# Solving only the two 16-row diagonal blocks in lanes, on VectorE, in a chunked linear-attention kernel on one Trainium2 core

## The chip, the cores and the metric

The kernel runs on one core of a Trainium2 chip. The metric is the device time of one execution in microseconds (us). Before the change it is 4899.63 us, the median of three runs (4899.49 to 4907.41).

## What is computed

A layer of 8192 tokens, 512 features and 16 heads of 32 features adds three terms: the input, a quantized matrix product of the normalised input, and an attention with a state `S` of 32x32 per head that every token updates twice:

```
bs1 = k . S ;  S1 = S + a * bs1
S2 = exp(g)[:, None] * S1
bs2 = k . S2 ;  S3 = S2 + a * bs2 + k * v
o = q . S3
```

The outputs `o` of the last third of the tokens alone are used: they are gated, normalised and projected (`out3[:, -N:]` keeps rows 2N to 3N of a tripled sequence).

## The kernel before

`program` runs five stages one after the other, with a barrier between them: `project` twice (projections, norms and decays, for tokens 0 to 4095 and then 4096 to 8191, the second time with q), `chunks`, `chain_states` and `finish`. Everything between stages goes through DRAM scratch tensors. The change touches `chunks` and `chain_states`.

**chunks** cuts the sequence into chunks of 16 tokens. A chunk has 32 micro-steps (two per token), and its effect on the state is a linear map of 32 rows that needs the inverse of a unit lower triangular 32x32 matrix per chunk and head. The work is cut into 16 items (4 quarters of 2048 tokens, each with 4 groups of 4 heads), and an item into 8 pieces of 16 chunks. From item 8 on an item has query terms; they are needed in the maps of items 8 to 15. The body of the loop (`body(i, ...)`) is a pipeline of three: it *makes* item i, *solves* item i-1 and brings *out* the maps of item i-2; two more bodies at the end have nothing to make. Times of an item below are those of the body that makes it: bodies 2 to 9 bring out maps without query terms, 10 to 17 maps with them, and 8 and 9 make query terms but bring out none.

- *make*, per piece: VectorE (`front`, `back`) multiplies keys, gates and decays into row operands, from exponentials by ScalarE (`exponents`); TensorE multiplies them per chunk and head as 32x32 tiles (`products`, L1177); ScalarE copies the products out (`read_products`); VectorE turns operands over with 32x32 transposes and SyncE stores them (`out_right`).
- *lanes*, between two bodies: TensorE transposes the stacked products so that a partition holds one chunk and the free axis holds four 32x32 matrices; VectorE writes them into `tl` (L1151), ScalarE the lower left blocks (L994). Results come back the same way to `ttr` (L985).
- *solve*: GpSimd runs 30 elimination rounds of two chained operations over all 128 lanes (`solve_rounds`, L772 and L774), three or four rounds per piece.
- *out*, per piece and in two halves of eight chunks: SyncE loads the inverse, `lv` and `rec` (`load_left`) once the products of the half before have been made; TensorE forms `Y` (L1188) and from it the maps (L1201 to L1213); ScalarE copies them to `mb`; GpSimd makes a diagonal of decays (L909) that VectorE adds (`finish_maps`, L1099); SyncE stores `mb`.

**chain_states** runs the 512 chunk maps in a row: per step TensorE multiplies 16 maps with 16 states in two parts (L1410), VectorE adds the chunk's own offset to each part (L1364), and the new state feeds the next step. In the last 176 steps TensorE also forms outputs (L1432), to which VectorE adds an offset (L1384).

A wait on a semaphore holds back all that follows on the same engine; each engine and the queue of SyncE (all loads and stores of `chunks`) work strictly in program order.

Of the kernel before, what the change touches and what calls it, by code (L numbers as in the profile page):

```python
# [36 lines left out]
QGW = 1 + CH  # L37
# [5 lines left out]
MBQ = RWQ + 2 * HD  # L43
# [65 lines left out]
def program(nc, x_d, Wq_d, Wk_d, Wv_d, Wf1_d, Wf2_d, Wg_d, Wo1_d, Wo2_d, lnw_d, Wout_d,  # L109
# [6 lines left out]
        qg=(NQ * NG, P, NP, PU * QGW),  # L116
# [530 lines left out]
def chunks(nc, sems, ctx, consts, scratch):  # L647
# [13 lines left out]
    en, ff = sb("en", [P, NS * SUB1]), sb("ff", [P, NS * SUB1])  # L661
# [7 lines left out]
    vm = sb("vm", [P, PT, 2])  # L669
    rec = sb("rec", [P, 2, PU * RWQ])  # L670
    qg = sb("qg", [P, 2, PU * QGW])
# [3 lines left out]
    cst = sb("cstk", [P, UN, CH])  # L675
    ttr = sb("ttr", [P, 2 * NP, RB, MI])
    tl = sb("tl", [P, HG, MI, MI])
    lmask = sb("lmask", [P, CH, CH])
    qmask, cmask = sb("qmask", [P, CH]), sb("cmask", [P, SUB])
    tmpg = sb("tmpg", [P, HG, CH * (CH - 1)])  # L680

    tt = sb("tt", [P, 2, RB, MI])
    ld2 = sb("ld2", [P, 2, RB, 2 * HD])
    rc2 = sb("rc2", [P, 2, RB * RWQ])
    qg2 = sb("qg2", [P, 2, PU * QGW])
    ysb = sb("ysb", [P, 2, RB * RWQ])
# [7 lines left out]
    psD, psC, psY = ps("psD", 2), ps("psC", 1), ps("psY", 1)  # L694
    psM, psB = [ps(f"psM{c}", 1) for c in range(2)], [ps(f"psB{c}", 1) for c in range(2)]
# [32 lines left out]
    ROUNDS = [1 + (MI - 2) * p // NP for p in range(NP + 1)]  # L728
# [33 lines left out]
    def solve_rounds(eng, ch, tmp, h0, h1, first, last):  # L762


        nh = h1 - h0
        tlh = tl[:]
        for r in range(first, last):
            below, left = MI - 1 - r, r
            col = tlh[:, h0:h1, r + 1:MI, r:r + 1].to_broadcast([P, nh, below, left])
            row = tlh[:, h0:h1, r:r + 1, 0:r].to_broadcast([P, nh, below, left])  # L770
            t = tmp[:, 0:nh, 0:below * left].rearrange("p h (b l) -> p h b l", l=left)
            ch.link(eng.tensor_tensor(t, col, row, ALU.mult))  # L772
            acc = tlh[:, h0:h1, r + 1:MI, 0:r]
            ch.link(eng.tensor_tensor(acc, acc, t, ALU.add))  # L774

    def mbv(b, out_q):

        w = MBQ if out_q else MBN
        return mb[:, b, 0:PU * w].rearrange("p (u x) -> p u x", x=w)

    with nc.Block() as block:
        @block.sync
        def _(sp):
# [7 lines left out]
            def out_right(i, p, has_q):  # L791
                j = i * NP + p
                sp.wait_ge(tm_ready, j + 1 + 1)
                settle(sp, passed_sp)
                sp.dma_start(scratch["lv"][bass.ds(i, 1), :, p, :].rearrange("a p x -> p (a x)"),
                             lv[:, p % 2].rearrange("p u m d -> p (u m d)")).then_inc(store1[p % 2], 16)
                gw = PU * QGW if has_q else PU
                sp.dma_start(scratch["qg"][bass.ds(i, 1), :, p, 0:gw].rearrange("a p x -> p (a x)"),
                             qg[:, p % 2, 0:gw]).then_inc(store1[p % 2], 16)
                if has_q:  # L800
# [3 lines left out]
                             rec[:, p % 2]).then_inc(store1[p % 2], 16)  # L804

            def load_left(c, p):
                jo = c * NP + p
                rw = RB * RWQ
                for half in range(2):
                    sp.wait_ge(m_full, 2 * jo + half - 1 + 2)  # L810
                    settle(sp, passed_sp)
                    sp.dma_start(tt[:, half], ttr[:, 2 * p + half]).then_inc(left_in[half], 16)
                    sp.dma_start(ld2[:, half], scratch["lv"][bass.ds(c, 1), :, p, half * RB * 2 * HD:(half + 1) * RB * 2 * HD]
                                 .rearrange("a p x -> p (a x)")).then_inc(left_in[half], 16)
                    sp.dma_start(rc2[:, half], scratch["rec"][bass.ds(c, 1), :, p, half * rw:(half + 1) * rw]
                                 .rearrange("a p x -> p (a x)")).then_inc(left_in[half], 16)
# [16 lines left out]
            def body(i, has_q, make, solve, out, out_q):  # L833
# [3 lines left out]
                if out:  # L837
                    sp.wait_ge(tt_ready, i - 2 + 1 + 1)
# [7 lines left out]
                for p in range(NP):  # L846
# [157 lines left out]
        def _(dve):  # L1004
# [722 lines left out]
```

## Time and profile before

| | us |
|---|---|
| time of the profiled execution | 4902.57 |
| its span, first to last instruction | 4900.8 |
| both `project` stages | 0 to 1130 |
| `chunks` | 1130 to 3982 |
| `chain_states` | 3982 to 4555 |
| `finish` | 4555 to 4901 |
| busy over the span: TensorE, VectorE, ScalarE, GpSimd | 2969, 2990, 1471, 2241 |

In the timeline a row is a start, a length in us, the engine, the line, and what is written and read; in brackets stands how long the engine had been idle and what ended that. An fp32 matmul shows as two rows of the array's work, called passes here, so 64 matmuls show as x128. The clock column is the share of full speed that TensorE was granted.

### The profile page before, as it was taken

The page shows a single profiled execution, that of the slowest core. Times are in us where ns is not written, and L with a number is a line of the kernel's source. Part 1 is how long each engine was busy: PE and PEld are TensorE (multiplying, and loading weights), DVE is VectorE, ACT ScalarE, POOL GpSimd, SP SyncE. Part 2 cuts the span into 40 slices and gives each one's busy share as a digit, 9 for nine tenths or more (in the row PEclk, how much of TensorE's full clock was granted, in tenths as well). Part 3 has the DMA queues.
Part 4 walks back from the last instruction along what each step waited for, and adds up shares of the span by engine and source line. Part 5 has one row for each costly group of instructions (what it writes and reads, how often), then busy time and mean ns, then how long its engine had stood idle before and what let it go on. Part 6 is the DMA issues. An engine that isn't in the chain of part 4 may idle for free. (4 is left out here: it accounts for less than half of the span.)

```text
span 4900.8 us, 261914 instructions
## 1 busy us (share of the span) xinstructions
PE 2969.0 (61%) x116308; PEld 2209.3 (45%) x116324; DVE 2989.7 (61%) x5103; ACT 1471.1 (30%) x2639; POOL 2240.6 (46%) x1352
## 2 busy tenths in 40 slices
PE   6999499992255554555445546546446567667464
PEld 2443244442245444454445445445445555556232
DVE  4544344435877888878977877877875124445333
ACT  3656255451123222232223223223322210000233
POOL 3666265542755666657655654654655500000000
PEclk9999799995566666776677767767777655567677
DMA  2333333223245445454554544544554444557321
GB/s 85 114 105 105 102 108 120 95 96 124 89 139 182 154 166 170 160 182 141 175 170 170 191 155 171 184 165 153 186 173 155 140 157 135 171 186 214 100 68 54
DMA packets 410427, 700.00 MB, mean 143 GB/s; under 512 B 55908, under 2 KB 267792, under 8 KB 410193
## 3 DMA queue, kind: packets, MB, share of 16 engines
q1 hardware_dynamic: 393045, 685.83, 42.3%
q10 hardware_dynamic: 17148, 11.37, 0.8%
q8 instruction: 107, 1.75, 0.2%
q14 instruction: 127, 1.04, 0.1%
HBM read 338.63 MB, written 324.88 MB: 135 GB/s over the span
## 5 line engine op out<-in xcount | busy, mean ns | idle before, releaser
L1177 PE MATMUL c_psD<-c_lqx,c_rr 32*32 32x32 f32 (+1 forms) x16384 | 485.2, 242 | 1230.3 <-DVEq L1067 1214.0
L1177 PEld LDWEIGHTS c_psD<-c_lqx,c_rr 32*32 32x32 f32 x16384 | 449.1, 144 | 1244.4 <-issue 1244.4
L774 POOL TENSOR_TENSOR c_tl<-c_tl,c_tmpg 128x120 f32<-128x120 f32 (+14 forms) x480 | 771.0, 1606 | 37.6
L772 POOL TENSOR_TENSOR c_tmpg<-c_tl 128x120 f32<-128x120 f32 (+14 forms) x480 | 711.4, 1482 | 113.5 <-ACTq L998 85.4
L909 POOL TENSOR_TENSOR c_gi<-c_eye,c_qg 128x512 f32<-128x512 f32 x128 | 142.2, 1111 | 1049.7 <-DMA c_qg<-qg_scr 1039.3
L951 ACT ACTIVATE c_ysb<-c_psY 128x256 f32<-128x256 f32 (+1 forms) x256 | 113.9, 445 | 1251.0 <-PE c_psY L1188 1249.8
L1177 PE MATMUL c_psC<-c_lqx,c_r 32*32 32x16 f32 (+1 forms) x16384 | 475.1, 211 | 5.0 <-issue 5.0
L1177 PEld LDWEIGHTS c_psC<-c_lqx,c_r 32*32 32x32 f32 x16384 | 461.6, 148 | 5.8 <-issue 5.4
L1188 PE MATMUL c_psY<-c_rc,c_tt 32*32 32x32 f32 (+1 forms) x16384 | 289.3, 236 | 87.2 <-DMA c_rc<-rec_scr 62.4
L1188 PEld LDWEIGHTS c_psY<-c_rc,c_tt 32*32 32x32 f32 x16384 | 258.4, 140 | 107.1 <-issue 98.7
L1208 PE MATMUL c_psB<-c_ld,c_ysb 32*32 32x32 f32 x8192 | 285.4, 206 | 25.0 <-issue 25.0
L1201 PE MATMUL c_psM<-c_ysb,c_ld 32*32 32x48 f32 x8192 | 286.5, 221 | 14.6 <-issue 11.2
L1099 DVE TENSOR_TENSOR c_mb<-c_mb,c_gi 128x512 f32<-128x512 f32 x128 | 121.6, 950 | 270.6 <-ACT c_mb L960 172.3
L1210 PE MATMUL c_psB<-c_ld,c_ysb 32*16 32x32 f32 x8192 | 282.9, 199 | 0.0
L1208 PEld LDWEIGHTS c_psB<-c_ld,c_ysb 32*32 32x32 f32 x8192 | 263.9, 113 | 15.4 <-issue 15.4
L1059 DVE TENSOR_TENSOR c_lqx<-c_src,c_dm 128x256 f32<-128x256 f32 x256 | 269.2, 1091 | 0.0
L1210 PEld LDWEIGHTS c_psB<-c_ld,c_ysb 32*16 32x16 f32 x8192 | 246.5, 101 | 12.2 <-issue 12.2
L1201 PEld LDWEIGHTS c_psM<-c_ysb,c_ld 32*32 32x32 f32 x8192 | 236.3, 116 | 23.5 <-issue 19.9
L1410 PE MATMUL s_psP<-s_S,s_m 32*32 32x32 f32 x8192 | 174.2, 238 | 83.7 <-DVE s_S L1364 44.8
L1410 PE MATMUL s_psP<-s_S,s_mo 32*32 32x32 f32 x8192 | 159.0, 226 | 98.6 <-DMA s_mo<-mq_scr 75.1
L1056 DVE TENSOR_TENSOR c_rr<-c_src,c_en 128x512 f32<-128x512 f32 x128 | 153.3, 1197 | 99.2 <-ACT c_he L935 73.0
L1023 DVE TENSOR_TENSOR c_dm<-c_src 128x288 f32<-128x288 f32 x128 | 100.4, 784 | 175.3 <-DMA c_src<-src_scr 101.3
(292 smaller groups left out, 7825.1 us busy)
## 6 DMA issues: line engine op xcount, KB each, us to landing
lv_scr<-c_lv SPq DMA_DIRECT2D x128, 512.0 KB
c_ld<-lv_scr SPq DMA_DIRECT2D x256, 256.0 KB, 3.0
mq_scr<-c_mb SPq DMA_DIRECT2D x64, 896.0 KB, 5.1
s_mo<-mq_scr SPq DMA_DIRECT2D x64, 896.0 KB
rec_scr<-c_rec SPq DMA_DIRECT2D x128, 384.0 KB
c_rc<-rec_scr SPq DMA_DIRECT2D x256, 192.0 KB, 3.0
c_src<-src_scr SPq DMA_DIRECT2D x64, 656.0 KB, 7.2
c_src<-src_scr SPq DMA_DIRECT2D x64, 528.0 KB, 5.5
```

What stands on the lines that cost most here:

```text
L772: ch.link(eng.tensor_tensor(t, col, row, ALU.mult))
L774: ch.link(eng.tensor_tensor(acc, acc, t, ALU.add))
L909: pool.tensor_tensor(gi[:, p % 2], eye[:].unsqueeze(1).to_broadcast([P, PU, HD]), qg2[:, p % 2, 0:PU].unsqueeze(2).to_broadcast([P, PU, HD ...
L1056: dve.tensor_tensor(rr[0][:].rearrange("p u (c s m) -> p (u c) s m", c=2, m=2), kk, nn, ALU.mult)
L1059: dve.tensor_tensor(v2(lq[:, :, c * CH:(c + 1) * CH]), halves(aa, c), halves(ep, c), ALU.mult)
L1099: last = dve.tensor_tensor(m[:, :, 0:HD], m[:, :, 0:HD], gi[:, b], ALU.add)
L1177: last = nc.tensor.matmul(ps[r, o:o + n], rr[k][r, u], lqx[r, u, x:x + n], start=True, stop=True)
L1188: last = nc.tensor.matmul(psY[r, u * yw:(u + 1) * yw], tt[r, half, u], rc2[r, half, u * RWQ:u * RWQ + yw], start=True, stop=True)
L1201: nc.tensor.matmul(psM[half][r, y:y + RWQ], l[r, 0:HD], ysb[r, half, y:y + RWQ], start=True, stop=True)
L1208: nc.tensor.matmul(psB[half][r, u * 2 * HD:u * 2 * HD + HD], ysb[r, half, y:y + HD], l[r, HD:2 * HD], start=True, stop=True)
L1210: last = nc.tensor.matmul(psB[half][h * HD:h * HD + CH, u * 2 * HD + HD:(u + 1) * 2 * HD], ysb[r, half, y + HD:y + RWQ], l[r, HD:2 * HD], ...
L1410: last = nc.tensor.matmul(psP[f][r, (g % NF) * HD:(g % NF + 1) * HD], tile[r, par, g, c * w:c * w + HD], S[r, a, g], start=True, stop=True)
```

## The change

In lanes only the two 16x16 diagonal blocks are inverted, 14 rounds on VectorE in place of 30 on GpSimd. The lower left block is merged by TensorE per piece: a product `G` (L1161 of the new kernel) goes through ScalarE to a second product (L1180), which accumulates onto the diagonal blocks (L1177) to give the inverse. Offsets and decays are no longer added by VectorE: a product with a diagonal (`gq`, L1204) starts the accumulation, and one product 64 columns wide (L1209) gives map and offset at once. In `chain_states` the state is stored with 32 further rows that hold an identity, so that one product of 64 rows adds the offset; VectorE then only copies one part and ScalarE the other.

Cut to its core:

```diff
-MBQ = RWQ + 2 * HD
+MBQ = 2 * RWQ
...
-        qg=(NQ * NG, P, NP, PU * QGW),
+        gq=(NQ * NG, P, NP, PU * RWQ),
+        ct=(NQ * NG, P, NP, PU * CH),
...
-    en, ff = sb("en", [P, NS * SUB1]), sb("ff", [P, NS * SUB1])
+    en, ff = sb("en", [P, 2, NS * SUB1]), sb("ff", [P, 2, NS * SUB1])
...
-    SOLVE_STEPS = 2 * (MI - 2)
+    SOLVE_STEPS = 2 * (CH - 2) + 1
...
+            def load_blocks(c, p):
...
+                sp.wait_ge(t_full, jo + 1)
...
+            def load_maps(c, p, out_q):
...
+                sp.wait_ge(m_full, 2 * jo + 1)
...
+                        solve_rounds(dve, ch, ROUNDS[p], ROUNDS[p + 1])
...
+                                last = nc.tensor.matmul(psY[r, u * CH:(u + 1) * CH], ct2[r, u * CH:u * CH + MI],
+                                                        dc2[r, u * CH:(u + 1) * CH], start=True, stop=True)
...
+                                last = nc.tensor.matmul(psT[r, u * CH:(u + 1) * CH], dt2[r, u], gsb[r, u * CH:(u + 1) * CH],
+                                                        start=False, stop=(u == PU - 1))
...
+                                    last = nc.tensor.matmul(psM[side, x:x + yw], ld2[r, half * RB + u], ysb[r, half, u * yw:(u + 1) * yw],
+                                                            start=False, stop=(u == RB - 1))
...
-                    dve.tensor_tensor(S[:, b, gs], tile[:, par, gs, c * w + b0:c * w + b0 + HD],
-                                      psP[f][:, 0:NF * HD].rearrange("p (g v) -> p g v", v=HD), ALU.add).then_inc(s_done[f], 1)
...
+                dve.tensor_copy(S[:, (c + 1) % 2, parts[F]].rearrange("p g h v -> p (g h v)"), psP[F][:, 0:SW2]).then_inc(s_done[F], 1)
...
+                                last = nc.tensor.matmul(psP[f][side.start:side.start + HD, y:y + HD], tile[side, par, g, x:x + HD],
+                                                        S[side, c % 2, g, h], start=True, stop=True)
```

In the new kernel `r` is the 32 rows of a head, `side` 64 rows or columns: heads 0 and 1 write one bank of `psM`, on different sides, heads 2 and 3 the other; in `chain_states` both sides write one bank. The operands of *out* have one buffer each (`rc2`, `ld2`, `gq2`, `ct2`, `dc2`, `dt2`), loaded a piece at a time. `load_blocks` waits until the inverse of the piece before has been formed, `load_maps` until its maps have. The row operands `en`, `ff` and `vm` have two buffers now.

SyncE in `chunks`, around the loads of one piece without queries, before (`c_tt` is the inverse, `c_ld` and `c_rc` are the stored operands):

```order
L795 DMA lv_scr<-c_lv 128x1024
L798 ISA
L798 DMA qg_scr<-c_qg 128x16
L803 ISA
L803 DMA rec_scr<-c_rec 128x768
L810 ISA
L812 DMA c_tt<-c_ttr 128x256
L813 ISA
L813 DMA c_ld<-lv_scr 128x512
L815 ISA
L815 DMA c_rc<-rec_scr 128x384
```

The same place now (`c_ct`, `c_dc` and `c_dt` are the blocks to be merged, `c_gq` the diagonal with query rows, `mn_scr` the stored maps):

```order
L815 DMA c_ct<-ct_scr 128x256
L816 DMA c_dc<-c_dc 128x256
L817 DMA c_dt<-c_dt 128x512
L822 ISA
L824 ISA
L824 DMA c_rc<-rec_scr 128x768
L825 ISA
L825 DMA c_ld<-lv_scr 128x1024
L826 DMA c_gq<-gq_scr 128x512
L829 REGISTER_ALU
L832 DMA mn_scr<-c_mb 128x1024
```

The loads of a half have become loads of a piece, those of the blocks and of the diagonal are new, and the store of a piece's maps now follows the loads for the next piece directly.

VectorE at the end of a piece in the same loop, before (`c_mb` are the maps that get the decays):

```order
L1079 TENSOR_TENSOR c_qg<-c_ff 128x16
L1081 STREAM_TRANSPOSE c_lv<-c_l 128x16x32
L1082 STREAM_TRANSPOSE c_lv<-c_vm 128x16x32
L1083 STREAM_TRANSPOSE c_rec<-c_re 128x16x32
L74 REGISTER_ALU
L1093 ISA
L1094 REGISTER_ALU
L1099 TENSOR_TENSOR c_mb<-c_mb,c_gi 128x16x32
```

And now, with the first rounds of the solve:

```order
L1068 TENSOR_TENSOR c_gq<-c_eye,c_gam 128x512
L1071 STREAM_TRANSPOSE c_lv<-c_l 128x16x32
L1072 STREAM_TRANSPOSE c_lv<-c_vm 128x16x32
L1073 STREAM_TRANSPOSE c_rec<-c_re 128x16x32
L73 REGISTER_ALU
L1104 ISA
L773 TENSOR_TENSOR c_tmp<-c_tl 128x8x14
L73 ISA
L775 TENSOR_TENSOR c_tl<-c_tl,c_tmp 128x8x14
```

VectorE has lost the addition to the maps and gained the diagonal and, in each of seven pieces, four chained operations; GpSimd has no instruction left in the loop of `chunks`.

TensorE at the end of a piece, before (the first two of the alternating rows of the maps):

```order
L1184 REGISTER_ALU
L1188 MATMUL c_psY<-c_rc,c_tt 32x32 x32
L1204 MATMUL c_psM<-c_ysb,c_ld 32x32 x4
L1213 MATMUL c_psM<-c_ld,c_ysb 32x32 x4
```

And now, from the merge on (the rows of `products` between the two fences are left out):

```order
L1171 REGISTER_ALU
L1177 MATMUL c_psT<-c_dc,c_eye_hi 32x256 x4
L1177 MATMUL c_psT<-c_dc,c_eye_lo 32x256 x4
L1180 MATMUL c_psT<-c_gsb,c_dt 32x16 x64
L1150 MATMUL c_psD<-c_lqx,c_rr 32x48 x4
```

```order
L1150 MATMUL c_psC<-c_lqx,c_r 32x24 x4
L1193 MATMUL c_psY<-c_rc,c_tt 32x32 x64
L1199 ISA
L1204 MATMUL c_psM<-c_gq,c_eye 64x256 x4
L1209 MATMUL c_psM<-c_ysb,c_ld 64x32 x32
```

The merge has come in before the second half of `products`, `Y` is formed for a whole piece behind it, and the maps take half as many products, each 64 columns wide.

## Rows read from the trace of the kernel before

**Rows 1.** Windows: length; busy TensorE, weight loads, VectorE, ScalarE, GpSimd; clock, DMA share, GB/s.

```profile
1547.00:1702.00 155.00, 80.14 (x5208) 75.88 (x5200) 124.64 (x161) 43.53 (x100) 101.29 (x69) 0.68 0.50 164
...
3982.00:4232.00 250.00, 174.37 (x8205) 145.95 (x8209) 112.87 (x514) 0.00 (x0) 0.31 (x1) 0.50 0.47 142
4232.00:4322.00 90.00, 52.92 (x2562) 44.40 (x2559) 34.90 (x160) 0.00 (x0) 0.00 (x0) 0.50 0.60 194
4322.00:4555.00 233.00, 160.22 (x11264) 150.83 (x11264) 117.29 (x528) 0.00 (x0) 0.00 (x0) 0.69 0.64 195
```

**Rows 2.** Page, costliest groups: the solve on GpSimd; a wide product on TensorE.

```profile
L774 POOL TENSOR_TENSOR c_tl<-c_tl,c_tmpg 128x120 f32<-128x120 f32 (+14 forms) x480 | 771.0, 1606 | 37.6
L772 POOL TENSOR_TENSOR c_tmpg<-c_tl 128x120 f32<-128x120 f32 (+14 forms) x480 | 711.4, 1482 | 113.5 <-ACTq L998 85.4
...
L608 PE MATMUL p_psA<-p_xnT,p_wk 128*128 128x512 f32 x256 | 114.6, 606 | 0.0
```

**Rows 3.** Timeline, VectorE: first piece of items 1, 2, 8, 10 and 15.

```profile
1236.05 0.93 DVE L1056 TENSOR_TENSOR c_rr<-c_src,c_en 128x512 f32<-128x512 f32 x1 [1.18 <-ACT c_he L935]
...
1376.63 1.46 DVE L1056 TENSOR_TENSOR c_rr<-c_src,c_en 128x512 f32<-128x512 f32 x1 [1.27 <-ACT c_he L935]
...
2306.31 0.69 DVE L1056 TENSOR_TENSOR c_rr<-c_src,c_en 128x512 f32<-128x512 f32 x1 [1.09 <-ACT c_he L935]
...
2644.00 0.69 DVE L1056 TENSOR_TENSOR c_rr<-c_src,c_en 128x512 f32<-128x512 f32 x1 [1.11 <-ACT c_he L935]
...
3569.00 0.97 DVE L1056 TENSOR_TENSOR c_rr<-c_src,c_en 128x512 f32<-128x512 f32 x1 [0.29 <-DVE c_he L1024]
```

**Rows 4.** Timeline, VectorE in item 0, where GpSimd is idle.

```profile
1167.72 0.69 DVE L1056 TENSOR_TENSOR c_rr<-c_src,c_en 128x512 f32<-128x512 f32 x1 [3.36 <-ACT c_he L935]
...
1169.34 0.42 DVE L1066 TENSOR_TENSOR c_lqx<-c_src,c_ff 128x256 f32<-128x256 f32 x1
1169.90 0.42 DVE L1068 TENSOR_TENSOR c_l<-c_src,c_ff 128x256 f32<-128x256 f32 x1
...
1170.58 0.42 DVE L1070 TENSOR_TENSOR c_re<-c_src,c_he 128x256 f32<-128x256 f32 x1
...
1174.15 0.45 DVE L1024 TENSOR_TENSOR c_he<-c_src 128x288 f32<-128x288 f32 x1
1176.20 0.69 DVE L1056 TENSOR_TENSOR c_rr<-c_src,c_en 128x512 f32<-128x512 f32 x1 [1.59 <-ACT c_he L935]
```

**Rows 5.** Timeline, VectorE and GpSimd side by side in item 5.

```profile
1900.63 2.08 DVE L1070 TENSOR_TENSOR c_re<-c_src,c_he 128x256 f32<-128x256 f32 x1
...
1902.51 2.22 POOL L774 TENSOR_TENSOR c_tl<-c_tl,c_tmpg 128x912 f32<-128x912 f32 x1
```

**Rows 6.** Windows, the busiest 5 us of the transfers in `chunks`; columns as in rows 1.

```profile
1884.00:1889.00 5.00, 1.47 (x128) 1.35 (x128) 3.40 (x3) 1.84 (x5) 4.84 (x3) 1.00 0.96 336
```

**Rows 7.** DMA issues: what moves, queue, count, size, us from issue to landing.

```profile
c_ld<-lv_scr SPq DMA_DIRECT2D x256, 256.0 KB, 3.0
...
c_src<-src_scr SPq DMA_DIRECT2D x64, 528.0 KB, 5.5
```

**Rows 8.** Timeline, TensorE: `Y` at the lower clock; first and last row of 128 map passes.

```profile
1853.87 1.08 PE L1188 MATMUL c_psY<-c_rc,c_tt 32*32 32x32 f32 x64 [0.15 <-issue]
...
2418.33 0.23 PE L1204 MATMUL c_psM<-c_ysb,c_ld 32*32 32x32 f32 x5
...
2419.36 0.24 PE L1213 MATMUL c_psM<-c_ld,c_ysb 32*32 32x32 f32 x6
```

**Rows 9.** Timeline, VectorE: last piece of item 4, first piece of item 5.

```profile
1815.90 1.72 DVE L1056 TENSOR_TENSOR c_rr<-c_src,c_en 128x512 f32<-128x512 f32 x1
...
1847.16 1.32 DVE L1056 TENSOR_TENSOR c_rr<-c_src,c_en 128x512 f32<-128x512 f32 x1 [1.57 <-ACT c_he L935]
```

**Rows 10.** Timeline, VectorE in `chain_states`: the two parts of two steps in a row.

```profile
4100.79 0.50 DVE L1364 TENSOR_TENSOR s_S<-s_m,s_psP 128x64 f32<-128x64 f32 x2 [0.36 <-PE s_psP L1410]
...
4101.65 0.50 DVE L1364 TENSOR_TENSOR s_S<-s_m,s_psP 128x64 f32<-128x64 f32 x2 [0.36 <-PE s_psP L1410]
```

More of the change, by code:

```diff
@@ L803, in out_right @@
                 sp.dma_start(scratch["rec"][bass.ds(i, 1), :, p, :].rearrange("a p x -> p (a x)"),
-                             rec[:, p % 2]).then_inc(store1[p % 2], 16)
-            def load_left(c, p):
+                             rec[:, b]).then_inc(store1[b], 16)
+            def load_blocks(c, p):
                 jo = c * NP + p
[L808 to L816, printed above, removed]
@@ L877, in link @@
                 pool.wait_ge(pool_setup, n[0] + 1)
-            for t in (lqx, rr[1], vm, tl, rec, qg):
+            for t in (lqx, rr[1], vm, tl, tlt, rec, dt, ct2, eye, eye_lo, eye_hi):
                 link(pool.memset(t[:], 0.0))
@@ L969, in body @@
                     if out:
-                        read_y(p, 0)
+                        read_g(p)
+                    if make and p + 1 < NP:
+                        exponents(p + 1)
+                    if out:
+                        read_inverse(p)
                     if make:
@@ L1159, in _ @@
             heads = [slice(h * HD, (h + 1) * HD) for h in range(HG)]
+            sides = [slice(h % 2 * 2 * HD, (h % 2 + 1) * 2 * HD) for h in range(HG)]
             def body(i, has_q, make, solve, out, out_q):
@@ L1179, in products @@
                         return last
-                    def y_products(half):
-                        pe.wait_ge(left_in[half], jo * 48 + 48 + 1)
+                    if out:
+                        pe.wait_ge(merge_in, jo * 48 + 48 + 1)
                         settle(pe, passed_pe)
-                        pe.wait_ge(y_read, jo * 2 + half + 1)
+                        pe.wait_ge(y_read, jo + 1)
                         settle(pe, passed_pe)
-                        for u in range(RB):
+                        for u in range(PU):
@@ L1290, in plain_groups @@
     def plain_groups(eng, body):
-        for q, a, b, _ in plain:
+        for q, a, b in plain:
             with eng.Fori(0, (b - a) // (2 * RN)) as i:
@@ L1301, in mixed_groups @@
             assert (b - a) % (2 * RO) == 0
-            if out or not outputs_only:
-                with eng.Fori(0, (b - a) // (2 * RO)) as i:
-                    for par in range(2):
-                        body(q, i * (2 * RO) + (a + par * RO), i + n0 // 2, i + o0 // 2, par, out)
+            with eng.Fori(0, (b - a) // (2 * RO)) as i:
+                for par in range(2):
+                    body(q, i * (2 * RO) + (a + par * RO), i + n0 // 2, i + o0 // 2, par, out)
             n0 += (b - a) // RO
@@ L1316, in _ @@
             pool.memset(S[:], 0.0).then_inc(zeroed, 1)
+            pool.wait_ge(zeroed, 2 + 1 + 1)
+            for e in range(2):
+                for a in range(2):
+                    rows = S[e * 2 * HD + HD:(e + 1) * 2 * HD, a].rearrange("p g h v -> p (g h) v")
+                    pool.affine_select(out=rows, in_=rows, compare_op=ALU.not_equal, fill=1.0, base=0,
+                                       pattern=[[0, 2 * NG], [-1, HD]], channel_multiplier=1).then_inc(zeroed, 1)
         @block.sync
```

475 lines of the change are left out of this document (233 added, 242 removed).

## Prediction

> **What bounds it now.** I read the stages first, then the spacing of the items in `chunks`, then single operations.
>
> `chunks` takes 2852 of 4901 us, `chain_states` 573: per stage 250, 90 and 233 for 256 plain steps, 80 with query maps and 176 with outputs [rows 1]. The rest does not change and is priced at nothing.
>
> Items begin at the first rows of their first pieces [rows 3]: item 1 lasts 1376.63 - 1236.05 = 140.6 us, items 2 to 7 (2306.31 - 1376.63)/6 = 155, items 8 and 9 168.8, and 10 to 14 (3569.00 - 2644.00)/5 = 185; I take 185 for 15 too. In a typical item of 155 us VectorE is busy 125 and GpSimd 101, TensorE 80 at a granted clock of 0.68, and the DMA engines half [rows 1]. So VectorE looks like the bound, with GpSimd behind it.
>
> But most of VectorE's time is not its own. In item 0, where GpSimd is idle, a product of 256 elements takes 0.42 us, a piece comes every 1176.20 - 1167.72 = 8.5 us, and 1.59 of these are a wait for ScalarE's exponentials [rows 4]. Beside the solve the same line takes 2.08 us, and the next GpSimd operation begins as it ends and takes 2.22 [rows 5]: the two engines take turns. The solve is 771 + 711 = 1482 us of such turns [rows 2]. What limits an item is that alternation, and it goes.
>
> **VectorE after.** Item 0's piece is 1174.60 - 1167.72 = 6.9 us of work [rows 4]. The exponentials have two buffers, so the 1.6 us wait goes; the diagonal of 512 elements adds 0.7 and a dependent step 0.2: 7.8. The solve: 0.69 - 0.42 us for 256 more elements is 1.05 ns an element, 0.07 us are fixed per operation (0.34 from start to start), and a dependent successor starts 0.22 later (1169.34 to 1169.90 against 0.34) [rows 4]. Fourteen rounds over 8 blocks of r(15-r) elements are 4480 elements, twice: 8960 x 1.05 = 9.4 us, plus 28 x 0.29 = 8.1, together 17.5 an item or **2.5 per piece** in seven pieces. So 10.3 a piece; query terms add about 1000 elements in six operations, two dependent: 2.0, so 12.3.
>
> **Transfers after.** Sizes follow from the tiles, as 256 KB for half of `lv` [rows 7]. Before, a plain piece moved 3104 KB. Now it moves 528 `src`, 512 `lv`, 256 `gq`, 128 `ct` and 384 `rec` for making, 512 for the blocks, 1152 for the map operands and 512 maps: 3984 KB, 4.08 MB. Pieces of items 10 to 15 move 4624 KB (3872 before), of 8 and 9 4240. The busiest stretch moved 336 GB/s at a share of 0.96 [rows 6], so 350 at most: **11.7, 13.5 and 12.4 us** a piece, where 50% was used. What was cover becomes a limit.
>
> **TensorE after.** 64 passes of `Y` took (1.08 - 0.24)/63 = 13.3 ns each at the lower clock (0.24 is one pass); 128 map passes came 1.03 us/122 = 8.4 ns apart at the higher [rows 8]. A plain piece now has 256 passes of `products`, 128 each for `G`, the merge, `Y` and maps, 768, and 32 passes 256 wide at eight times that. That is 8.6 us at the higher clock and 13.6 at the lower. I charge the 16-wide passes in full, nothing being shown that is cheaper. With two round trips through ScalarE (`Y` and inverse) of 1.6 us: 10.2 to 15.2. Scaled by columns to 48, pieces of 10 to 15 need 10.5 to 16.6 plus 3.0: 13.5 to 19.6.
>
> These prices assume four products at a time, as now. The row: a pass 512 wide takes 114.6/256 = 0.45 us near the full clock [rows 2], 28 ns per 32 columns, and the 8.4 ns passes [rows 8] overlap at least three deep, though all four row groups write one bank. The Trainium skill ("TensorEngine Tiling (Array Packing)", Gotcha 1: PSUM Pressure) says that different row tiles cannot access the same PSUM bank at once. By that rule the new 64-wide and 64-deep products, which share banks too, would cost twice what I charge; by the row they do not. I go by the row; the other is the last rival.
>
> **A new loop.** The map operands have one buffer: when a piece's maps are made, SyncE issues 1152 KB for the next, which must land (256 KB took 3.0 us and 528 KB 5.5 [rows 7], so about 6), then `Y`, copy and maps follow: 6 + 1.1 + 1 + 2.8 = 11 at the higher clock, 13 at the lower. Behind these loads SyncE waits for ScalarE's copy before it stores the maps, and then for the next inverse: transfers cannot run without gaps.
>
> **Piece and item.** Plain pieces: VectorE 10.3, transfers 11.7, TensorE 10.2 to 15.2, loop 11 to 13. I take 13.0, near the transfers with 1.3 for gaps, since shorter pauses should keep the clock above the lower level. For 8 and 9: 12.3, 12.4, about 10.7 to 15.6, so 14.0. For 10 to 15: 12.3, 13.5, 13.5 to 19.6; 16.0. From the last piece's start to the next item's first there are 31.3 us now [rows 9]. GpSimd's share of it goes, the lower left blocks need no lanes, but `Y` and maps of the last piece now end later and still precede the transposes. I take 30, 30 and 31.
>
> Item 1: 7 x 10.4 + 27 = 100, saves 41. Items 2 to 7: 7 x 13 + 30 = 121, saves 34 x 6 = 204. Items 8 and 9: 128, 41 x 2 = 82. Items 10 to 15: 143, 42 x 6 = 252. Item 0 saves 5, the longer set-up of constants costs as much. The two bodies that only bring out lose the solve but get the loop above: nothing, from -30 to +30. **`chunks` saves 579.**
>
> **chain_states.** A plain step takes 4101.65 - 4100.79 = 0.86 us at the lower clock [rows 10]. Products 64 deep run two at a time instead of four: at 26.7 ns a pass a part's 16 passes take 0.21 longer, and its copy of 128 elements 0.07 longer, so 1.15 at the lower clock; at the higher 0.85. I take 1.0: 256 x 1.0 and the present 30 us of load stalls, +36. The 80 steps stay. Output steps have 64 such passes, 0.85 us at the higher clock, so 1.0 with overhead; with 768 KB of maps per four steps for 896 I put the 1.32 of now [rows 1] at 1.2: -21. Net +15; bounds -40 and +180 (1.15 and 1.85 a step).
>
> **Sum:** 4902.6 - 579 + 15 = 4338.6 for the profiled execution. That execution was 2.9 over the median of the runs: **4336**.
>
> **Rivals.**
> - *Transfers alone set the piece.* For: at 0.96 they ran while TensorE was at full clock [rows 6]. Against: SyncE's waits. 112, 117 and 125.5 us an item save 258 + 104 + 357 + 41 = 760: 4140.
> - *TensorE stays at the lower clock and sets the piece.* For: granted 0.68 in `chunks`, 0.50 in the plain chain [rows 1]. Against: these come with long idle stretches before each burst. 136.5, 139 and 168 us an item save 111 + 60 + 102 + 41 = 314; with the chain as forecast 4600, with its upper bound 4765.
> - *Slower:* products that share a bank do not overlap. Place: maps and chain. Then a plain step at the lower clock has 32 passes of 53 ns, 1.7 us, and takes 2.0, an output step 3.6: 542 + 160 + 634 = 1336 in the chain, +763. Maps at half the rate add 3.4 and 5.1 us to the lower clock's pieces, 18.6 and 24.7, so that items of 160, 163 and 204 us cost 30 - 12 + 114 - 41 = 91 more: 5754. It decides for slower once a chain step averages some 2.2 us; at the higher clock it stays at 1.1 and 1.9, and the time would be 4500. That is the skill's rule above, taken to its end; four groups on one bank at 8.4 ns [rows 8] speak against it.
> - *No change,* if VectorE still shared its turns: GpSimd has no instruction left in the loop.
>
> **Numbers.** Forecast (4200 to 4480) 0.52, transfers alone 0.20, lower clock 0.23, slower 0.04, no change 0.01. From 4090 (the first rival with the chain's gain) to 4680 (the midst of the second) the range holds about 8 in 10. A measurement of this kernel tells some 0.2%, 10 us, from no change: faster 0.95, same 0.01, slower 0.04.
>
> **What would show it.** Right: products of 256 elements on VectorE at 0.42 us throughout; no GpSimd rows in the loop; a DMA share of 0.8 to 0.9; pieces 13 and 16 us apart; chain steps near 1 us. Wrong: VectorE idle half of an item before the first product of a piece; a clock of 0.5 to 0.6 in `chunks` with TensorE busy all through; SyncE waiting over 3 us a piece on the maps; map passes over 20 ns apart.

## The result, and the profile after

The changed kernel takes 5146.37 us (median of four runs, 5106.57 to 5150.69), the kernel before 4903.52 in the same session: a ratio of 1.048, 95% interval 1.042 to 1.053. It is slower by 5%; the forecast was 4336 us. The profiled execution took 5150.69 us with a span of 5149.0; the accounts below go by that span and the 4900.8 of before.

The page of the changed kernel: busy times, the queues, four of the costliest groups.

```profile
PE 3623.6 (70%) x128340; PEld 2695.0 (52%) x128356; DVE 2117.2 (41%) x4607; ACT 1681.7 (33%) x3023; POOL 628.4 (12%) x288
...
q8 instruction: 335, 5.49, 0.5%
...
L1161 PE MATMUL c_psY<-c_dc,c_ct 32*32 32x16 f32 x16384 | 219.3, 198 | 358.0 <-issue 230.1
...
L1161 PEld LDWEIGHTS c_psY<-c_dc,c_ct 32*32 32x32 f32 x16384 | 206.7, 133 | 374.9 <-issue 373.9
...
L1010 DVE TENSOR_TENSOR c_dm<-c_src 128x288 f32<-128x288 f32 x128 | 58.6, 458 | 589.7 <-DMA c_src<-src_scr 527.1
...
L1409 PE MATMUL s_psP<-s_S,s_mo 64*32 64x32 f32 x8192 | 214.9, 205 | 109.1 <-ACT s_S L1330 71.9
```

VectorE and GpSimd did what was expected of them: 2117 and 628 us busy where 2990 and 2241 had been. TensorE's row holds the surprise: ahead of `G` (L1161) it stood still for 358 us, most of it for "issue", that is for nothing the profile names. And queue 8, which carries instructions in packets of 5.49 MB / 335 = 16 KB, has 335 of them; before it had 107.

The windows of the changed kernel: item 1, items 3 and 5, items 8, 10 and 12, then the last two bodies (columns as in [rows 1]).

```profile
1238.00:1328.00 90.00, 40.36 (x2186) 38.78 (x2190) 73.83 (x166) 28.10 (x66) 0.00 (x0) 0.55 0.50 171
1516.00:1720.00 204.00, 131.93 (x6464) 116.36 (x6464) 73.46 (x165) 47.71 (x96) 0.00 (x0) 0.61 0.47 163
1945.00:2175.00 230.00, 143.01 (x6464) 125.71 (x6464) 73.87 (x165) 48.33 (x98) 0.00 (x0) 0.54 0.43 145
2587.00:2736.00 149.00, 110.47 (x6497) 98.68 (x6501) 87.49 (x213) 51.71 (x113) 0.00 (x0) 0.80 0.68 238
2878.00:3038.00 160.00, 116.22 (x6518) 100.78 (x6518) 87.64 (x214) 58.50 (x122) 0.00 (x0) 0.83 0.68 247
3195.00:3353.00 158.00, 113.99 (x6464) 98.33 (x6464) 87.61 (x214) 58.21 (x120) 0.00 (x0) 0.85 0.67 241
3830.00:3985.00 155.00, 110.33 (x4341) 89.94 (x4345) 2.29 (x5) 33.39 (x47) 0.00 (x0) 0.62 0.40 135
3985.00:4130.00 145.00, 107.39 (x4008) 86.27 (x3999) 0.00 (x0) 26.33 (x38) 0.00 (x0) 0.54 0.39 129
```

Items 2 to 7, with the fewest columns and bytes, are the slow ones: 204 and 230 us, although no engine is busy for more than two thirds and the DMA engines for less than half. Item 10 has as many of TensorE's passes, wider ones, and takes 160.

First pieces of items 2, 8 and 10 and last piece of item 15, from VectorE's timeline of the changed kernel:

```profile
1327.98 0.69 DVE L1043 TENSOR_TENSOR c_rr<-c_src,c_en 128x512 f32<-128x512 f32 x1 [0.58 <-ACT c_he L917]
...
2587.25 0.69 DVE L1043 TENSOR_TENSOR c_rr<-c_src,c_en 128x512 f32<-128x512 f32 x1 [0.58 <-ACT c_he L917]
...
2878.46 0.69 DVE L1043 TENSOR_TENSOR c_rr<-c_src,c_en 128x512 f32<-128x512 f32 x1 [0.29 <-DVE c_he L1011]
...
3782.28 0.69 DVE L1043 TENSOR_TENSOR c_rr<-c_src,c_en 128x512 f32<-128x512 f32 x1 [0.27 <-PE c_psC L1150]
```

The last piece of item 15 before:

```profile
3709.39 1.78 DVE L1056 TENSOR_TENSOR c_rr<-c_src,c_en 128x512 f32<-128x512 f32 x1 [1.79 <-ACT c_he L935]
```

Against this row and [rows 3], the 248.2 us between the spans divide as follows. The chain is counted from its first product (3990.0 before, 4143.8 after) to the last product of its steps (4551.8 and 4799.7); what follows that differs by 0.3.

| stretch | before | after | difference |
|---|---|---|---|
| up to item 2 | 1376.6 | 1328.0 | -48.7 |
| items 2 to 7 | 929.7 | 1259.3 | +329.6 |
| items 8 and 9 | 337.7 | 291.2 | -46.5 |
| item 10 to the last piece of 15 | 1065.4 | 903.8 | -161.6 |
| from there to the chain | 280.6 | 361.5 | +80.9 |
| the chain | 561.8 | 655.9 | +94.1 |

One row takes back more than all the gains. TensorE's timeline at a piece's end in item 5, and the same place in item 10:

```profile
1983.98 1.11 PE L1209 MATMUL c_psM<-c_ysb,c_ld 32*64 32x32 f32 x64
1990.12 0.61 PE L1161 MATMUL c_psY<-c_dc,c_ct 32*32 32x16 f32 x31 [5.03 <-issue]
1996.49 1.51 PE L1161 MATMUL c_psY<-c_dc,c_ct 32*32 32x16 f32 x97 [5.75 <-issue]
...
2000.79 0.23 PE L1150 MATMUL c_psC<-c_lqx,c_r 32*32 32x16 f32 x2 [2.10 <-issue]
...
2935.89 1.12 PE L1209 MATMUL c_psM<-c_ysb,c_ld 32*64 32x48 f32 x64
2937.49 1.25 PE L1161 MATMUL c_psY<-c_dc,c_ct 32*32 32x16 f32 x128 [0.48 <-issue]
```

In item 5 the group stops 31 passes after the loop's top, in the midst of products that wait for nothing. The next stop comes 97 + 29 passes later. A pass is a weight load and a matmul; with the waits between the groups that is about 256 instructions, and a packet of 16 KB holds 256 if an instruction has 64 bytes. From the end of the maps at 1984 to 2022 queue 8 brings nine packets, two before `G` begins and one while it stands. The transfer view, item 5 and then item 10 (packets, MB, share):

```profile
q8 instruction: 45, 0.74, 1.5%
...
q8 instruction: 9, 0.15, 0.4%
```

So the first theory, **A**: TensorE's program for a piece is a hardware loop; in items 2 to 7 its instructions are fetched anew while it runs, and TensorE waits for them. Its rivals: **B**, the ring of single-buffered loads and SyncE's strict order set the piece; **C**, the low granted clock does. For the loss in the chain there are **D**, ScalarE, which now also copies half of the state, and **E**, the products or loads themselves.

### The profile page after: what moved, and what is told of

It reads as the page before. It is cut to its first block and busy times, and to the rows that moved or that the text cites. A ratio compares the mean times of both kernels' runs of the same rounds, so it can differ in the third digit from the quotient of the medians.

```text
span 5149.0 us, 284065 instructions
## 1 busy us (share of the span) xinstructions
PE 3623.6 (70%) x128340; PEld 2695.0 (52%) x128356; DVE 2117.2 (41%) x4607; ACT 1681.7 (33%) x3023; POOL 628.4 (12%) x288
## 3 DMA queue, kind: packets, MB, share of 16 engines
q8 instruction: 335, 5.49, 0.5%
## 5 line engine op out<-in xcount | busy, mean ns | idle before, releaser
L1161 PE MATMUL c_psY<-c_dc,c_ct 32*32 32x16 f32 x16384 | 219.3, 198 | 358.0 <-issue 230.1
L1209 PEld LDWEIGHTS c_psM<-c_ysb,c_ld 32*64 32x64 f32 x16384 | 396.9, 170 | 78.3 <-issue 42.9
L1204 PE MATMUL c_psM<-c_gq,c_eye 32*64 32x256 f32 (+1 forms) x2048 | 256.5, 572 | 227.4 <-ACT c_ysb L949 160.4
L1161 PEld LDWEIGHTS c_psY<-c_dc,c_ct 32*32 32x32 f32 x16384 | 206.7, 133 | 374.9 <-issue 373.9
L956 ACT ACTIVATE c_mb<-c_psM 128x768 f32<-128x768 f32 (+1 forms) x192 | 169.2, 881 | 637.8 <-PE c_psM L1209 637.8
L1209 PE MATMUL c_psM<-c_ysb,c_ld 32*64 32x32 f32 (+1 forms) x16384 | 374.3, 248 | 0.0
L1409 PE MATMUL s_psP<-s_S,s_mo 64*32 64x32 f32 x8192 | 214.9, 205 | 109.1 <-ACT s_S L1330 71.9
L1409 PEld LDWEIGHTS s_psP<-s_S,s_mo 64*32 64x32 f32 x8192 | 188.6, 120 | 122.9 <-issue 122.2
L1409 PE MATMUL s_psP<-s_S,s_m 64*32 64x32 f32 x8192 | 190.8, 198 | 82.2 <-DVE s_S L1373 50.7
L1180 PEld LDWEIGHTS c_psT<-c_gsb,c_dt 32*32 32x32 f32 x16384 | 221.4, 129 | 50.9 <-issue 44.4
```

The costliest lines, as they stand in the source:

```text
L956: act.activation(mbv(b, yw)[:, us].rearrange("p u h x -> p h u x"), psM[:].rearrange("p (h x) -> p h x", h=2)[:, :, 0:n * yw].rearrange("p ...
L1161: last = nc.tensor.matmul(psY[r, u * CH:(u + 1) * CH], ct2[r, u * CH:u * CH + MI], dc2[r, u * CH:(u + 1) * CH], start=True, stop=True)
L1180: last = nc.tensor.matmul(psT[r, u * CH:(u + 1) * CH], dt2[r, u], gsb[r, u * CH:(u + 1) * CH], start=False, stop=(u == PU - 1))
L1204: nc.tensor.matmul(psM[side, x:x + RB * yw], eye[r], gq2[r, half * RB * yw:(half + 1) * RB * yw], start=True, stop=False)
L1209: last = nc.tensor.matmul(psM[side, x:x + yw], ld2[r, half * RB + u], ysb[r, half, u * yw:(u + 1) * yw], start=False, stop=(u == RB - 1))
L1409: last = nc.tensor.matmul(psP[f][side.start:side.start + HD, y:y + HD], tile[side, par, g, x:x + HD], S[side, c % 2, g, h], start=True, st ...
```

## The experiments

The loop has 400 products, 800 passes (6464 per item less 64 transposes, over 8 [the windows above]), so 1600 instructions, and the trace has 18 waits, register operations and branches beside them in a turn: 6.32 packets. It occurs three times in the program (items 2 to 7, 8 and 9, 10 to 15), each in another place.

**e1_aligned.** Increments of a semaphore that nobody waits for, ahead of the three loops, shift them.

```diff
+        for n, (a, b, has_q, out_q) in enumerate(turns(body)):
+            if pads:
+                for _ in range(pads[n]):
+                    settle(eng, passed_pe)
             with eng.Fori(a, b) as i:
...
-            run(pe, body)
+            run(pe, body, (113, 179, 128))
```

> The changed kernel with harmless semaphore increments (113, 179 and 128 of them, executed once each) put into TensorE's program ahead of the three item loops and nothing else. Theory A, instruction loading: TensorE's piece loop is 1618 instruction words of 64 bytes, 6.3 of the 16 KB packets of queue 8; where it lies so that it touches 8 of them it is loaded anew on every pass, where it touches 7 it stays. By the trace (45 packets of queue 8 in the 230 us of one of items 2 to 7, 7 to 9 in each item from 8 on) the first item loop is the one that lies badly, and the padding should put all three so that they touch 7. Then items 2 to 7 have 7 to 10 packets each, no 4 to 6 us stops inside the L1161 group, and take 140 to 160 us in place of 188 to 230: 6 x 55 to 65 us less, 4740 to 4830 us in all. Theory B, the single-buffered ring of loads and waits on SyncE's queue sets the piece: nothing moves, 5100 to 5160. Theory C, the low granted clock by itself: nothing moves either.

Measured 5062.51 us, 1.034 (1.032 to 1.036) of before. Items 3 to 7 took 141 to 150 us with 0 to 7 packets each, as A said; but items 8 and 9 took 314 and 286, with 72 and 70 packets. The windows of items 4 and 8:

```profile
1637.00:1778.00 141.00, 114.83 (x6438) 102.29 (x6439) 73.88 (x165) 47.58 (x96) 0.00 (x0) 0.73 0.66 230
2220.00:2534.00 314.00, 158.21 (x6488) 138.80 (x6489) 87.34 (x214) 51.47 (x113) 0.00 (x0) 0.53 0.34 117
```

B and C, by which nothing moves, fall as the cause of what moved here. The miss was the placing: I had counted the transposes between the bodies as four instructions, and they are two.

**e2_shifted.** As above with `(84, 0, 0)`.

> The changed kernel with 84 such increments ahead of the first item loop alone, which moves all later code of TensorE by a third of a packet. Theory A: the first two item loops then touch 7 packets and the third touches 8, so the stall moves: items 2 to 7 take 140 to 160 us with 7 to 10 packets of queue 8 each, items 10 to 15 take 190 to 230 us in place of 157, with 30 to 50 packets each; the total comes out within 100 us of the changed kernel's 5146. Theories B and C: items 2 to 7 stay at 188 to 230 us and items 10 to 15 at 157, 5100 to 5160 us.

Measured 6080.28 us, 1.241 (1.239 to 1.243). Items 3 to 7 came down to 136 to 143 us without a single packet, items 10 to 14, 158 in the changed kernel, took 324 to 329, with 71 to 73; items 8 and 9 stalled too. Windows of one item of each kind:

```profile
1900.00:2036.00 136.00, 109.92 (x6464) 97.96 (x6464) 73.39 (x166) 47.39 (x95) 0.00 (x0) 0.78 0.69 240
3445.00:3771.00 326.00, 170.74 (x6464) 138.98 (x6464) 87.09 (x214) 58.05 (x120) 0.00 (x0) 0.54 0.35 119
```

The stall moves with the place of the code, and the clock moves with it: 0.78 in item 6, which had 0.61, and 0.54 in item 12, which had 0.85. The total was not within the 100 us expected: a loop can miss on every turn, nine packets each, and a turn then takes 37 us in place of 16; in the changed kernel about every second turn of items 2 to 7 had missed.

**e3_four_src.** e1 with `NB = 4` source buffers, loads a piece earlier.

> As e1_aligned, and four source buffers in place of three, each load issued one piece earlier. Theory A alone (loading of code was the whole loss): the same as e1_aligned within 20 us. Theory B (SyncE's order and its waits hold the loads up; VectorE waits 27 us of an item's 157 for c_src): another 10 to 25 us of each of 14 items go, 150 to 300 us under e1_aligned.

Measured 5041.57 us, 1.028 (1.026 to 1.031), 21 us under e1, where A allowed 20 and B asked for 150 to 300. B explains little.

With the transposes counted right, and the first stop (31 passes, some 65 instructions behind the loop's top) as the mark, the loops' places are these, in packets:

| loop | begins at | ends at | packets touched | of queue 8 per item |
|---|---|---|---|---|
| changed kernel, first | 0.75 | 7.07 | 8 | 27 to 45 |
| changed kernel, second, third | 0.66, 0.58 | 6.98, 6.91 | 7 | 7 to 10 |
| e1, first, third | 0.19, 0.22 | 6.51, 6.55 | 7 | 0 to 7 |
| e1, second | 0.80 | 7.13 | 8 | 72, 70 |
| e2, first | 0.07 | 6.39 | 7 | 0 to 7 |
| e2, second, third | 0.99, 0.91 | 7.31, 7.24 | 8 | 70 to 73 |

Eight are too many, seven stay. The 7 to 10 of an item where the loop fits go with the one pass through the code between two bodies: in item 9 of the changed kernel (2736 to 2878 us) they start from 2738 to 2758 and at 2867. Where the stops come bears the count out. In items 8 and 9 of e1 and 10 to 15 of e2 the table puts the first packet's end 51 and 23 instructions behind the loop's top, some four of which come ahead of `G`; `G` stops after 24 and 12 passes, that is 48 and 24 instructions, within five of the table:

```profile
2308.72 0.51 PE L1164 MATMUL c_psY<-c_dc,c_ct 32*32 32x16 f32 x24 [4.79 <-issue]
2314.25 1.58 PE L1164 MATMUL c_psY<-c_dc,c_ct 32*32 32x16 f32 x104 [5.02 <-issue]
```

```profile
3480.03 0.40 PE L1164 MATMUL c_psY<-c_dc,c_ct 32*32 32x16 f32 x12 [4.27 <-issue]
3485.61 1.78 PE L1164 MATMUL c_psY<-c_dc,c_ct 32*32 32x16 f32 x116 [5.18 <-issue]
```

The Trainium skill ("Runtime: NRT & Kernel Launch", Instruction fetch mechanics) gives TensorE 128 KiB for instructions, refilled in blocks of 16 KiB; eight packets are that. The table agrees if one block is taken by what is fetched ahead, which no run here shows. The section also calls the cost of crossing a block mostly hidden, of code that is streamed through in order; the 5 us stops above come in a loop that returns to code no longer there.

**e4_placed.** Pads `(95, 21, 21)`, from that count.

> The changed kernel with 95, 21 and 21 increments ahead of the three item loops. From the runs so far, counting four instruction words for a product and two for a transpose (the trace has two and one loads and matmuls for each), the loops that stayed loaded began 0.62 to 0.77 of a 16 KB packet into one in that count (up to a constant), those that were loaded anew on every pass 0.35 to 0.54, the first loop of the changed kernel 0.29. These pads put all three at 0.66. Theory A: packets of queue 8 fall to under 60 in all (219 with the first padding, 335 without), items 2 to 7 take 136 to 150 us, items 8 and 9 145 to 150 in place of the 314 and 286 of the first padding, items 10 to 15 144 to 148: 4715 to 4760 us, faster than before by 3%. Theories B and C: no better than 5050.

Measured 4707.92 us, 0.965 (0.960 to 0.970): **faster than before**, on 137 idle instructions. Its page, and the windows of items 5, 9 and 13 and of the end of `chunks`:

```profile
q8 instruction: 65, 1.06, 0.1%
...
1767.00:1904.00 137.00, 110.90 (x6464) 98.38 (x6464) 73.80 (x165) 47.42 (x96) 0.00 (x0) 0.77 0.68 239
2334.00:2469.00 135.00, 106.35 (x6395) 95.06 (x6387) 87.52 (x214) 51.92 (x114) 0.00 (x0) 0.84 0.71 252
2925.00:3075.00 150.00, 108.68 (x6464) 94.62 (x6464) 87.47 (x214) 58.03 (x121) 0.00 (x0) 0.90 0.71 253
3400.00:3676.00 276.00, 178.09 (x7792) 146.93 (x7784) 1.46 (x4) 56.37 (x80) 2.22 (x5) 0.70 0.41 136
```

65 packets in all where 335 were (under 60 were expected), and 7 us less than the range expected.

**e10_short.** The other way to touch seven: the changed kernel unpadded, its loop 112 instructions shorter.

```diff
-                            for u in range(RB):
+                            for u in range(0 if half == 0 else RB - 1, RB):
```

> The changed kernel without any padding, where the piece loop is made 112 instruction words shorter (1506 in place of 1618) by leaving out 28 of the 32 map products of the second half of the units; that half of the maps is therefore wrong and everything after it. The first item loop begins at the same word as in the changed kernel. If what counts is how many packets the loop touches (place and length together), 1506 words there touch 7 and nothing is loaded anew within an item: items 2 to 7 with 7 to 10 packets of queue 8 each or none, 125 to 150 us; about 4650 to 4760 in all. If the place of the loop's start alone counts, or a length above the whole store: items 2 to 7 keep 25 or more packets and 180 us or more, over 5000 us in all. The products left out are by themselves worth about 0.5 us a piece.

Measured 4649.87 us, 0.949 (0.947 to 0.951). The first loop begins where it did and now ends at 6.63: items 2 to 7 took 136 to 140 us, with 7 to 9 packets, where they took 210 on average. Item 5:

```profile
1743.00:1880.00 137.00, 106.33 (x6032) 92.81 (x6036) 73.74 (x166) 48.01 (x96) 0.00 (x0) 0.75 0.68 240
```

The products left out, 4 us an item by the estimate above, are far from these 70 us. Length and place count together. It is not a better kernel, since it leaves work out.

**e5_sp_stores.** e4, and the chain's stores move from ScalarE to SyncE.

```diff
-                for h in range(HG):
...
-                    act.dma_start(dst, osb[h % 2 * 2 * HD:h % 2 * 2 * HD + CH, par, :, h // 2]).then_inc(o_out[par], 16)
...
+                    load(i, 1)
+                    store(q, i * (2 * RO) + a, (i + o0 // 2) * 2, 0)
+                    if not last:
+                        load(i + 1, 0)
+                    store(q, i * (2 * RO) + (a + RO), (i + o0 // 2) * 2 + 1, 1)
```

The rows behind it, from the changed kernel's timeline in `chain_states`:

```profile
4699.69 1.29 ACTq L1348 DMA_DIRECT2D o_scr<-s_osb  x3
...
4701.21 0.28 ACT L1330 ACTIVATE s_S<-s_psP 128x128 f32<-128x128 f32 x1 [2.81 <-issue]
4701.60 0.36 PEld L1409 LDWEIGHTS s_psP<-s_S,s_mo 64*32 64x32 f32 x16 [1.85 <-issue]
4701.64 0.44 PE L1409 MATMUL s_psP<-s_S,s_mo 64*32 64x32 f32 x16 [1.76 <-ACT s_S L1330]
```

> As e4_placed, and in chain_states the four stores of each group of outputs are issued by SyncE, behind the next load of maps, and no longer by ScalarE. Theory D: the chain's loss (656 us by the trace, 562 before, 577 forecast) is ScalarE, which now also brings half of the state out of PSUM and stands 2.8 us at each group while it issues the four stores; TensorE waits 72 us in 43 places for it. Then the chain takes 575 to 595 us and the kernel 60 to 80 us less than e4_placed. Rival E: the 64-row products and the two outputs' banks set the mixed steps by themselves: less than 15 us.

Measured 4704.19 us, 0.961 (0.959 to 0.963), no better than e4. The wait for ScalarE was gone, but TensorE now waited 95.4 us for the loads of `s_mo`, which stood behind the stores on SyncE's queue, and the chain grew from 653 to 674 us. D was half right and my remedy a new wait.

**e8_spread.** e4, and ScalarE issues one store behind each of the four steps of the next group.

```diff
                     advance(n * RO + (NPLAIN + c), c)
+                    if late:
+                        store(*late, c)
```

> As e4_placed, and in chain_states ScalarE still issues the stores of the outputs, but one behind each of the four steps of the next group, and no longer four in a row. e5_sp_stores showed TensorE's 68 us of waits for ScalarE gone and 95 us of waits for the loads of s_mo in their place, since the loads stood behind the stores on SyncE's queue; here nothing stands before the loads. Theory D: the chain goes from 652 us to 580 to 610, the kernel to 4630 to 4670 us. Rival E (the transfer of s_mo, 768 KB for a group, or the 64-row steps themselves set the mixed steps; before waited 75 us for s_mo): the waits move to s_mo and the chain stays above 630.

Measured 4652.52 us, 0.950 (0.946 to 0.953). What TensorE waited for ahead of the chain's products, e4 and then e8 (us, times):

```profile
  ACT s_S L1333: 68.0, 41
...
  DMA s_mo<-mq_scr: 14.5, 10
```

```profile
  DMA s_mo<-mq_scr: 28.3, 44
...
  ACT s_S L1333: 0.5, 1
```

The chain, from first product to last, went from 652.7 to 590.2 us. D holds; E has a small part, as the waits for `s_mo` doubled to 28.3. What stood ahead of ScalarE's copy in e4 was more than the issuing, though:

```profile
  DVE s_osb L1394: 63.7, 20
  issue: 62.2, 22
```

Ahead of the four stores ScalarE also waits for VectorE's last copy of outputs. e8 moves that wait away together with the stores (2.5 us are left of it), so how the gain divides between the two is not shown.

**e6_ring.** e5 with four source buffers and `c_rc` loaded as soon as its reader is done.

> As e5_sp_stores, and SyncE's ring in chunks loosened: four source buffers (each load a piece earlier), and the right rows c_rc loaded as soon as the product that reads them is done, two waits on TensorE in place of one. What is left of theory B: items 2 to 7 (141 us where 121 were forecast) and 10 to 15 (146) wait for loads; then 5 to 15 us of each of 14 items go, 70 to 200 us in all. If TensorE's own chain of groups at a granted clock of 0.66 to 0.73 sets items 2 to 7, they stay within 5 us of 141 and the whole within 60 us of e5_sp_stores.

Measured 4741.18 us, 0.970 (0.964 to 0.976): not faster than e5, and the items of 2 to 7 without packets still took 133 to 147 us. Waiting for loads is not what these pieces lose most to. The total does not settle B, though: the second wait makes TensorE's loop longer by three instructions, and items 10 to 14 had 2 to 9 packets each, where those of e5 had none from 11 on; the one with 2 took 140 us, the others 157 to 162.

**e7_filled.** e4 with work for TensorE in a wait that it has anyway.

```diff
+                        for k in range(3):
+                            nc.tensor.matmul(psT[:, k * P:(k + 1) * P], ident[:], ident[:], start=True, stop=True)
                         pe.wait_ge(y_read, jo + 1 + 1)
...
-            run(pe, body, (95, 21, 21))
+            run(pe, body, (95, 9, 9))
```

> As e4_placed, and in each piece of items 2 to 17 TensorE runs three 128x128 products of constants, into a bank that is free there, while ScalarE brings c_ysb out (a wait of 1.25 to 1.4 us in each piece); the results are not read, the pads are set so that the loops lie as in e4_placed. Theory C on what is left (the granted clock of 0.75 in items 2 to 7 and 0.65 to 0.75 in the two last bodies, 0.91 in items 10 to 15): the added work raises the clock to 0.85 or more there, the pieces of items 2 to 7 go from 14.9 to about 14 us, the last two bodies from 276 to 250 us: 40 to 100 us less than e4_placed. Rival: the loads and SyncE's order set the pieces, the clock costs nothing; the same as e4_placed within 25 us, or up to 60 us more if the three products outlast the wait.

Measured 4688.34 us, 0.957 (0.955 to 0.959) against e4's 0.965 (0.960 to 0.970), each beside its own runs of before: some 0.8%. Items 3 to 7 took 128 to 137 us where e4 had 137 to 140, at a granted clock of 0.79 to 0.83 for 0.68 to 0.78. These are one execution of each, and e7's is 60 us under its median, e4's 26, so the items show rather too much. The direction is C's. The size is 40 us by the ratios, the lower end of the 40 to 100 that I gave, and 20 by the medians, within the 25 of the rival; 0.85 was not reached. What the clock alone is worth stays open.

**e9_all.** e8, the filling of e7 and the four source buffers of e3.

> What the runs so far offer together: the placing of e4_placed, the stores spread as in e8_spread, the three filling products of e7_filled and four source buffers as in e3_four_src. If the gains add up: 4652 of e8_spread less 20 to 40 for the filling and 10 to 20 for the source buffers, 4590 to 4630 us; if the two loosen the same waits, 4620 to 4655.

Measured 4617.17 us, 0.944 (0.941 to 0.947): within the 4590 to 4630 of gains that add up, and the best version here, 5.6% under the kernel before and 10% under the changed one.

## Why the prediction was wrong

**The step that failed** is the piece of items 2 to 7, "TensorE 10.2 to 15.2, loop 11 to 13. I take 13.0". It counted passes and waits and took for granted that TensorE has its instructions. Measured from piece to piece within these items: 22.8 us in the changed kernel, 14.9 in e4. The item of 121 measured 210, and 142 in e4. This one cause set the sign of the result: with the loops placed, the same work runs 3.5% faster than before. None of the rivals held it; the one that ended slower named another place. It could have been asked for: the piece's loop grew from 640 passes (5200 weight loads in an item [rows 1], less 80 transposes, over 8) to 800, and 1600 instructions of 64 bytes are 100 KB; queue 8 stood on the page before with 107 packets. But that seven packets stay and eight do not is shown by these runs alone. Of the 21 us an item that e4 still has over the forecast, 13 lie in the spacing of the pieces and 8 between two items (38 us, where I took 30); their cause is open.

**VectorE: right.** With the solve on VectorE itself, an operation of 256 elements takes 0.42 us in every piece, as in item 0 [rows 4], where the same line had shared turns with GpSimd [rows 5]:

```profile
3079.96 0.42 DVE L1057 TENSOR_TENSOR c_re<-c_src,c_he 128x256 f32<-128x256 f32 x1
```

Item 1, forecast at 100, took 89.9.

**Items 8 to 15: the right way, too much saved.** 149 and 142, and 158 for 10 to 14, were measured, 128 and 143 forecast; in e4 142 on average for 8 and 9 and 146 to 150 for 11 to 14. For 10 to 14 the pieces were near (16.7 us apart, 16.0 forecast). What was mis-sized is the stretch from the last piece to the next item, 31 forecast and 41 measured: I took the price before from items 4 and 5, and in items 10 to 14 of that same trace the stretch is 43 to 44.

**Transfers: the ceiling was misread.** [rows 6] is not the busiest stretch of `chunks` before. This one is:

```profile
3174.00:3179.00 5.00, 4.25 (x28) 3.29 (x27) 0.53 (x2) 5.00 (x7) 0.00 (x0) 1.00 1.02 408
```

So "350 at most" was too low: at this rate a plain piece's 4.08 MB take 10 us, not 11.7. A DMA share of 0.8 to 0.9 was a sign of being right; the items shown have 0.43 to 0.68, those of e4 0.68 to 0.71.

**The clock: lower for a cause not foreseen.** In items 2 to 7 the granted clock, a mixture of 1.2 and 2.4 GHz, was 0.54 to 0.66 while TensorE stood still for code, and 0.68 to 0.78 in e4 without that. e4 ended at 4708, within the 4600 to 4765 of "TensorE stays at the lower clock", but by luck: that rival had items 10 to 15 at 168 us, where e4 has 146 to 150 from 11 to 14 at a clock of 0.90 to 0.92, and the two last bodies and the chain cost 67 and 91 us more than before instead.

**The map products: mis-sized.** I charged them as four at a time. The last body of the changed kernel, at the lower clock:

```profile
4041.69 2.78 PE L1193 MATMUL c_psY<-c_rc,c_tt 32*32 32x48 f32 x128 [1.00 <-DMA c_gq<-gq_scr]
4045.74 1.56 PE L1204 MATMUL c_psM<-c_gq,c_eye 32*64 32x384 f32 x8 [1.26 <-ACT c_ysb L949]
4047.04 1.93 PE L1209 MATMUL c_psM<-c_ysb,c_ld 32*64 32x48 f32 x64
4049.99 1.55 PE L1204 MATMUL c_psM<-c_gq,c_eye 32*64 32x384 f32 x8 [1.01 <-ACT c_mb L956]
4051.29 1.93 PE L1209 MATMUL c_psM<-c_ysb,c_ld 32*64 32x48 f32 x64
...
4060.54 2.78 PE L1193 MATMUL c_psY<-c_rc,c_tt 32*32 32x48 f32 x128 [1.06 <-DMA c_gq<-gq_scr]
```

Taking one pass (0.19 or 0.29 us) off, these 64 map passes of 48 columns come (1.93 - 0.29)/63 = 26 ns apart at the lower clock, where I took 13.3 scaled to 48 columns, 20. Those of 32 columns in item 5 come (1.11 - 0.19)/63 = 14.6 apart at the higher, where I took 8.4. Map passes over 20 ns apart were a sign of being wrong, and it came. The rule that I weighed and set aside, the Trainium skill's "TensorEngine Tiling (Array Packing)", Gotcha 1, would have had them at twice my charge: nearer for 32 columns, farther off for 48. `G`, four row groups on one bank, kept (1.25 - 0.19)/127 = 8.3 ns, as I had it. The map products did not make the kernel slower: in e4 they are the same.

**The last two bodies: mis-sized.** "Nothing, from -30 to +30" was +80.9 (e4: 347.3 against 280.6, +66.7). The rows above are its piece, 4060.54 - 4041.69 = 18.9 us, where my loop had 11 to 13: the two halves of the maps follow each other with a copy between them (I had 2.8 us for both; from 4045.74 to 4053.2 it is 7.5), at a clock of 0.54.

**chain_states: +15 forecast, +94.1 measured.** The difference in its three stretches, from the products' rows:

| steps | forecast | measured | e8 |
|---|---|---|---|
| 256 plain | +36 | +14.4 | +20.4 |
| 80 with query maps | 0 | +3.5 | +0.7 |
| 176 with outputs | -21 | +76.2 | +7.2 |

The 64-deep products were not the loss: a plain step took 0.92 us between the stalls, where I took 1.0. The step that failed is "so 1.0 with overhead" for the steps with outputs: I gave ScalarE a copy in every step and did not ask what else it does. Four stores a group and the wait ahead of them, already in its program, held that copy up and cost 62 us. That e8 comes within 14 us of the forecast is in part luck, since its plain steps are better than forecast and its output steps worse.

## What to carry to other kernels

When a change lengthens a hardware loop, count the loop's instructions and the packets that it touches, and look at the instruction queue's row and at "issue" stops inside a group of equal operations: here 137 idle instructions were worth some 8%. Before giving an engine a step of a serial chain, list everything that it issues and waits for between two such steps, its DMA starts too. A row called the busiest should be looked for over the whole stage. When a remedy moves a queue entry, say what it is put in front of.

## What the hardware showed unexpectedly

- A loop of 1618 instructions on TensorE stayed loaded when it touched seven 16 KB packets, and was fetched anew, nine packets and 32 to 37 us a turn, when it touched eight. In the changed kernel's own first loop, which reaches into the eighth by some 17 instructions, only about half of the turns missed; why is open. So is why e5 and e8, with e4's code in `chunks`, had nine packets more than e4 between two items, e5 twice and e8 once.
- The 64 map passes of item 5, 32 columns each, and of item 10, 48, took 1.11 and 1.12 us [the rows of both pieces above], both at a granted clock of 1.00: a pass's price there did not depend on its columns.
- The granted clock fell with TensorE's stops and rose when they went: 0.54 and 0.77 for the same item 5 in the changed kernel and in e4.
